# Cross-attention in a decoder layer: the two key chunks of the exponentials are added on GpSimd, half the ones products go, and the maxima are transposed into another bank

### What does this kernel compute?

```python
qh = (q @ Wq + bq).reshape(B, LQ, 16, 32).transpose(0, 2, 1, 3)
kh = (k @ Wk + bk).reshape(B, LKV, 16, 32).transpose(0, 2, 1, 3)
vh = (v @ Wv + bv).reshape(B, LKV, 16, 32).transpose(0, 2, 1, 3)
scores = jnp.einsum('bhqd,bhkd->bhqk', qh, kh) * scale
attn = jax.nn.softmax(scores, axis=-1)
out = jnp.einsum('bhqk,bhkd->bhqd', attn, vh)
concat = out.transpose(0, 2, 1, 3).reshape(B, LQ, D_MODEL)
return concat @ Wo + bo
```

### What was edited?

GpSimd adds the two key chunks of the exponentials of each group into a new tile `both` (two buffers), and the ones products read the sum, one product for each head instead of two. They are issued one group later than the products with the values (the last group's between the two halves of the key projection). Each group gets a bank of its own for its outputs (4 to 7, before 4 and 5), so the input's transposes move to banks 0 and 1. The maxima are transposed into bank 2 instead of bank 0, and their transposition no longer waits for the low queries. A slot of `pt` is rewritten after the value products and after the addition. The context is held in one buffer instead of two, its high part is made after the sixth exponential, and its low part stands behind the first addition in GpSimd's order. VectorE's division of the last group comes behind the low part of the input, and ScalarE's order behind the exponentials changes with it. The reciprocal is written into `o`, without a tile of its own.

```diff
+        both = [sb(f"both{i}", [P, GH, L]) for i in range(2)]
             def transpose_x(b, par):
-                    after(pe, vs, b, back=1)
+                    after(pe, exps, b, back=2)
+                    after(pe, q_los, b, back=1)
             def project_keys(b, j):
-                after(pe, outs, b, GROUPS - 1 + j, 2)
+                after(pe, outs, b, j + 1, 2)
             def project_values(b, c):
-                after(pe, xt_los, b)
+                after(pe, cx_los, b)
+                after(pe, outs, b, c + 3, 2)
+                after(pe, vs, b, back=1)
-            def weigh(b, par, g):
+            def weigh(b, par, g, newest):
                 after(pe, exps, b, GH * (g + 1))
-                for left, lhs in ((0, v[par]), (L, None)):
-                    for c in range(NC):
-                        for j in range(GH):
-                            h = GH * g + j
-                            last = pe.matmul(bank[4 + g % 2][j * DH:(j + 1) * DH, left:left + L],
-                                             ones[:, :] if lhs is None else lhs[:, c, h * DH:(h + 1) * DH],
-                                             pt[:, h % SLOTS, c * L:(c + 1) * L], start=c == 0, stop=c == NC - 1)
+                for c in range(NC):
+                    for j in range(GH):
+                        h = GH * g + j
+                        last = pe.matmul(bank[4 + g][j * DH:(j + 1) * DH, 0:L], v[par][:, c, h * DH:(h + 1) * DH],
+                                         pt[:, h % SLOTS, c * L:(c + 1) * L], start=c == 0, stop=c == NC - 1)
+                last.then_inc(av_mm.sem, 1)
+
+            def weight_sums(b, g):
+                after(pe, boths, b, g + 1)
+                for j in range(GH):
+                    last = pe.matmul(bank[4 + g][j * DH:(j + 1) * DH, L:2 * L], ones[:, :], both[g % 2][:, j, :], start=True, stop=True)
                 last.then_inc(pv_mm.sem, 1)
-            def transpose_max(b, newest):
+            def transpose_max(b):
                 after(pe, maxes, b)
-                after(pe, q_los, newest)
                 for c in range(NC):
-                    last = pe.transpose(bank[0][0:H2, c * P:(c + 1) * P], mx[:, c, :], ident[:, :])
+                    last = pe.transpose(bank[2][0:H2, c * P:(c + 1) * P], mx[:, c, :], ident[:, :])
...
                 for g in range(1, GROUPS):
                     for j in range(GH):
                         scores(b, par, g * GH + j, ahead)
-                    weigh(b, par, g - 1)
-                weigh(b, par, GROUPS - 1)
+                    weigh(b, par, g - 1, plus(b, 1) if ahead else b)
+                    if g > 1:
+                        weight_sums(b, g - 2)
+                weigh(b, par, GROUPS - 1, plus(b, 1) if ahead else b)
+                weight_sums(b, GROUPS - 2)
...
                     if ahead > 1:
                         project_keys(mb_, j)
+                    if j == 0:
+                        weight_sums(b, GROUPS - 1)
...
             def exponent(b, h):
                 if h % GH == 0:
-                    after(act, pv_mm, b, (g - 1) if g >= 2 else GROUPS + g - 1, 0 if g >= 2 else 1)
+                    after(act, av_mm, b, (g - 1) if g >= 2 else GROUPS + g - 1, 0 if g >= 2 else 1)
+                    after(act, boths, b, (g - 1) if g >= 2 else GROUPS + g - 1, 0 if g >= 2 else 1)
...
                     exponent(b, h)
-                    if h == H2 - GH - 1 and ahead > 1:
+                    if h == GH + 1 and ahead > 1:
                         context_high(mb_, par)
-                    if h == H2 - 3:
+                    if h == H2 - 1:
                         out_high(b, 0)
...
-                for g in range(GROUPS):
+                for g in range(GROUPS - 1):
                     normalize(b, g)
...
                 if ahead > 1:
                     x_low(mb_)
+                normalize(b, GROUPS - 1)
                 some(range(2, 4))
...
+            def both_chunks(b, g):
+                after(pool, exps, b, GH * (g + 1))
+                after(pool, pv_mm, b, (g - 1) if g >= 2 else GROUPS + g - 1, 0 if g >= 2 else 1)
+                first = GH * g % SLOTS
+                chunks = pt[:, first:first + GH, :]
+                pool.tensor_tensor(both[g % 2][:, :, :], chunks[:, :, 0:L], chunks[:, :, L:2 * L], ALU.add).then_inc(boths.sem, 1)
...
             def step(b, par, ahead):
+                both_chunks(b, 0)
                 if ahead > 1:
                     context_low(plus(b, 2), par)
+                for g in range(1, GROUPS):
+                    both_chunks(b, g)
                 for g in range(GROUPS):
                     out_low(b, g)
```

More of the change, by code:

```diff
@@ L1161, in cross_layer @@
         bv = sb("bv", [P, KT])
-        bv_rows = sb("bv_rows", [P, KT, P])
         bo = sb("bo", [P, D])
         xr = [sb(f"xr{i}", [P, NC, D]) for i in range(2)]
-        cx = [sb(f"cx{i}", [P, CT, L]) for i in range(2)]
+        cx = sb("cx", [P, CT, L])
         cx_hi = sb("cx_hi", [P, CT, L], F32R)
@@ L1182, in cross_layer @@
         pt = sb("pt", [P, SLOTS, NC * L])
-        rec = sb("rec", [P, L])
+        both = [sb(f"both{i}", [P, GH, L]) for i in range(2)]
+        bv_rows = both[0][:, :, :].rearrange("p h n -> p (h n)")[:, 0:KT * P].rearrange("p (k n) -> p k n", k=KT)
         o = sb("o", [P, GROUPS, L])
@@ L1200, in cross_layer @@
         st_mm = sig("st_mm", H2)
+        av_mm = sig("av_mm", GROUPS)
         pv_mm = sig("pv_mm", GROUPS)
@@ L1221, in cross_layer @@
         cx_los = sig("cx_los", 1)
+        boths = sig("boths", GROUPS)
         o_los = sig("o_los", GROUPS)
@@ L1266, in load @@
             def load(b, par):
-                after(sp, cx_los, b, back=2)
-                sp.dma_start(cx[par][:, :, :], io["ctxt"][index(b)].rearrange("(k p) t -> p k t", p=P)).then_inc(cx_in[par], 16)
+                after(sp, cx_los, b, back=1)
+                sp.dma_start(cx[:, :, :], io["ctxt"][index(b)].rearrange("(k p) t -> p k t", p=P)).then_inc(cx_in[par], 16)
                 after(sp, x_bo, b, back=2)
@@ L1340, in _ @@
         def _(pe):
-            for x in (xt_mm, k_mm, q_mm, v_mm, sm_mm, st_mm, pv_mm, mt_mm, wo_mm):
+            for x in (xt_mm, k_mm, q_mm, v_mm, sm_mm, st_mm, av_mm, pv_mm, mt_mm, wo_mm):
                 x.open(pe)
@@ L1346, in transpose_x @@
                 for j in range(2):
-                    after(pe, vs, b, back=1)
+                    after(pe, exps, b, back=2)
+                    after(pe, q_los, b, back=1)
                     for k in (2 * j, 2 * j + 1):
                         for c in range(NC):
-                            last = pe.transpose(bank[6 + j][:, (k % 2) * L + c * P:(k % 2) * L + (c + 1) * P],
+                            last = pe.transpose(bank[j][:, (k % 2) * L + c * P:(k % 2) * L + (c + 1) * P],
                                                 xr[par][:, c, k * P:(k + 1) * P], ident[:, :])
@@ L1414, in scores @@
                 last.then_inc(st_mm.sem, 1)
-            def weigh(b, par, g):
+            def weigh(b, par, g, newest):
                 after(pe, exps, b, GH * (g + 1))
-                after(pe, vs, b)
+                after(pe, vs, newest)
                 if g >= 2:
-                    after(pe, outs, b, g - 1)
+                    after(pe, outs, b, g + 1, 1)
                 else:
                     after(pe, y_s, b, 4, 1)
-                for left, lhs in ((0, v[par]), (L, None)):
-                    for c in range(NC):
-                        for j in range(GH):
-                            h = GH * g + j
-                            last = pe.matmul(bank[4 + g % 2][j * DH:(j + 1) * DH, left:left + L],
-                                             ones[:, :] if lhs is None else lhs[:, c, h * DH:(h + 1) * DH],
-                                             pt[:, h % SLOTS, c * L:(c + 1) * L], start=c == 0, stop=c == NC - 1)
+                for c in range(NC):
[8 more added lines that the diff above has]
+                    last = pe.matmul(bank[4 + g][j * DH:(j + 1) * DH, L:2 * L], ones[:, :], both[g % 2][:, j, :], start=True, stop=True)
                 last.then_inc(pv_mm.sem, 1)
-            def transpose_max(b, newest):
+            def transpose_max(b):
                 after(pe, maxes, b)
-                after(pe, q_los, newest)
                 for c in range(NC):
-                    last = pe.transpose(bank[0][0:H2, c * P:(c + 1) * P], mx[:, c, :], ident[:, :])
+                    last = pe.transpose(bank[2][0:H2, c * P:(c + 1) * P], mx[:, c, :], ident[:, :])
                 last.then_inc(mt_mm.sem, 1)
@@ L1447, in project_out @@
                     if ahead and k == KT - 3:
-                        transpose_max(plus(b, 1), newest)
+                        transpose_max(plus(b, 1))
                 last.then_inc(wo_mm.sem, 1)
@@ L1477, in _ @@
                 scores_for_max((0, 0), 0, h)
-            transpose_max((0, 0), (0, 1))
+            transpose_max((0, 0))
             pe.wait_ge(w_los, 5)
```

(35 more changed lines are left out.)

### Where does the old version spend its time?

How to read it: one execution, slowest core, us unless ns; L and a number is a source line. 1 busy time by engine, 2 the same in 40 slices (tenths; PEclk the granted TensorE clock), 3 DMA queues, 4 the chain that set the end, 5 groups by cost and what they waited for, 6 DMA issues and landing times. The chain is left out here.

```text
span 1927.5 us, 40124 instructions
## 1 busy us (share of the span) xinstructions
PE 1788.4 (93%) x14248; PEld 1489.0 (77%) x14248; DVE 1158.9 (60%) x2059; ACT 698.8 (36%) x1450; POOL 468.6 (24%) x552
## 2 busy tenths in 40 slices
PE   3999999999999997689999999999869999999998
PEld 2778888888888875567787777777558989889896
DVE  5576777777777764367777777777644233333323
ACT  6444445544444431434434434443331111111111
POOL 3234444444444331212312222221200000000000
PEclk8899999999999997889999999999879999999999
DMA  4111121111111110735455444544160110101010
GB/s 137 23 32 46 50 57 41 41 42 42 41 41 55 43 43 12 215 84 139 110 126 125 122 122 123 128 114 116 46 215 23 43 44 22 44 22 44 22 44 22
DMA packets 165801, 137.68 MB, mean 71 GB/s; under 512 B 65136, under 2 KB 135792, under 8 KB 165744
## 3 DMA queue, kind: packets, MB, share of 16 engines
q1 hardware_dynamic: 165744, 136.93, 25.8%
HBM read 57.70 MB, written 28.31 MB: 45 GB/s over the span
## 5 line engine op out<-in xcount | busy, mean ns | idle before, releaser
L92 PE MATMUL f_bank<-f_xt_hi,f_w 128*128 128x256 f32 x1024 | 292.3, 285 | 1.8 <-DVE f_xt_lo L2003 1.8
L94 PE MATMUL f_bank<-f_xt_hi,f_w 128*128 128x256 f32 x1024 | 290.2, 283 | 0.0
L93 PE MATMUL f_bank<-f_xt_lo,f_w 128*128 128x256 f32 x1024 | 288.6, 282 | 0.0
L2013 DVE TENSOR_SCALAR f_hq<-f_bank,f_b 128x256 fp8e4<-128x256 f32 x128 | 61.8, 483 | 253.0 <-ACT f_hq L1969 252.3
L1969 ACT ACTIVATE f_hq<-f_bank,f_b 128x256 fp8e4<-128x256 f32 x128 | 60.5, 473 | 402.6 <-PE f_bank L94 402.6
L92 PEld LDWEIGHTS f_bank<-f_xt_hi,f_w 128*128 128x128 f32 x1024 | 193.9, 189 | 3.9 <-issue 2.1
L93 PEld LDWEIGHTS f_bank<-f_xt_lo,f_w 128*128 128x128 f32 x1024 | 194.6, 190 | 0.4
L94 PEld LDWEIGHTS f_bank<-f_xt_hi,f_w 128*128 128x128 f32 x1024 | 192.6, 188 | 0.0
L1645 DVE TENSOR_REDUCE c_mx<-c_bank 128x2 f32<-128x512 f32 x256 | 164.9, 686 | 36.8 <-PE c_bank L1395 36.8
L1560 ACT ACTIVATE c_pt<-c_bank 128x512 f32<-128x512 f32 x256 | 132.2, 615 | 89.6 <-PE c_bank L1412 89.6
L1660 DVE RECIPROCAL c_rec<-c_bank 128x256 f32<-128x256 f32 x64 | 112.5, 1758 | 53.9 <-PE c_bank L1428 52.3
(11 more groups left out here) (225 smaller groups left out, 4514.7 us busy)
## 6 DMA issues: line engine op xcount, KB each, us to landing
c_kst<-c_k_hi SPq DMA_DIRECT2D x128, 128.0 KB, 2.3
c_qst<-c_q_hi SPq DMA_DIRECT2D x128, 128.0 KB, 3.4
d_xt<-in_xt SPq DMA_DIRECT2D x16, 518.0 KB, 4.5
d_xn<-in_x SPq DMA_DIRECT2D x16, 512.0 KB, 3.6
x_scratch<-d_xn SPq DMA_DIRECT2D x16, 512.0 KB, 2.8
c_xr<-x_scratch SPq DMA_DIRECT2D x16, 512.0 KB, 4.7
c_kst<-c_k_lo SPq DMA_DIRECT2D x64, 128.0 KB, 2.3
c_qst<-c_q_lo SPq DMA_DIRECT2D x64, 128.0 KB, 3.2
```

The lines of the kernel that those rows point to most:

```text
L92: pe.matmul(out, lhi, rhi, start=first, stop=False)
L93: pe.matmul(out, lhi, rlo, start=False, stop=False)
L94: return pe.matmul(out, llo, rhi, start=False, stop=last)
L2013: dve.tensor_scalar(hq[:, par, m, :], bank[j % 4][:, L:2 * L], b1[:, m:m + 1], 0.0, ALU.add, ALU.max, saturate=False)\
```

### How fast was the old version?

| | |
|---|---|
| median of 3 runs | 1929.85 us (1929.76 to 1930.85) |
| profiled execution | 1929.35 us, span 1927.5 us |
| TensorE matmul busy over the span | 1788.4 us (93%) |
| VectorE busy | 1158.9 us (60%) |
| ScalarE busy | 698.8 us (36%) |
| GpSimd busy | 468.6 us (24%) |

### What did the forecast say?

The prediction took TensorE to set the pace, VectorE close behind. Each step ends 2.4 us later less 0.7 us for the transposition: 1.7 us, 24 us over 14 steps, giving 1953 us, between 1920 and 1970 us.

### Did it help?

The kernel now needs 0.84% more time.

The changed kernel takes 1944.88 us (median of 4 runs, 1943.72 to 1946.11) against 1929.8 us before (1927.83 to 1930.85): ratio 1.0084, 95% interval [1.0072, 1.0097]. It is slower by 0.84%, or 15 us.

The account below looks back on a forecast made before the run.

Parts of the forecast that it names:

- TensorE sets the pace: In a full cross-attention step, TensorE was taken as the limit, busy 35.67 of 36.71 us, with VectorE close behind.
- TensorE saves 2 us a step and then waits them away: Halved ones products save TensorE about 0.5 us a group, 2 us a step, lost again waiting for VectorE's maxima.
- the fourth group of exponentials waits for the second addition: These exponentials overwrite what GpSimd's second addition still reads, so they end near 1066.2 rather than 1065.0.
- An addition of 2.6 us: Each of four added GpSimd additions of 128x1024 a step was counted at 2.6 us; the nearest form took 2.73.
- the third reciprocal starts 2.4 us later: On VectorE, after the fourth group's products and third sum, it starts near 1067.6 instead of 1065.20.
- the step ends as much later less the transposition: Each full step ends 2.4 us later less 0.7 us for the transposition: 1.7 us, 24 us over 14 steps.
- The path that was named: GpSimd's additions and context low part delay the fourth group's exponentials, then its products, third sum and third reciprocal, by 2.4 us.
- the transposition gives 0.6 to 0.7 us a step: The transposition of the maxima no longer waits for the low queries, saving 0.6 to 0.7 us a step.
- The last two steps: Steps after the 14 full ones, called shorter; the forecast sum of 24 us counted only the 14.

### Why was the prediction right in its direction and too large in its size?

The main cause, outright: in the middle of a step the pace is VectorE's and not TensorE's. From the first division to the eighth of the step's sixteen score maxima VectorE has 16.3 us of work and, in the changed kernel, only 1.6 us of gaps (25.24 less 7.34 is 17.9), and TensorE's next scores wait for those maxima. The change takes about 1.7 us a step from TensorE (a group's ones products take 0.62 to 0.64 us instead of 1.05), which VectorE does not hand on, and starts VectorE's divisions 2.17 us later (7.34 instead of 5.17 us into the step), because GpSimd's additions and the order on TensorE deliver the softmax sums later. The eighth maximum ends 1.88 us later, the transposition of the maxima without its wait gives 0.74 us back, and the step grows from 36.71 to 37.85 us.

How that 1.88 us splits was measured by undoing it, one thing after the other. Moving the context's low part out from between the first two additions, with no work left out, brought the eighth maximum 1.01 us sooner and the kernel from 1944.88 to 1934.26 us. Putting the ones products ahead of the next group's value products as well brought it 0.87 us sooner still, to the place it had before the change, and the kernel to 1920.19 us, below the 1929.65 us that the kernel before took beside it. Taking 0.81 us from one reciprocal of VectorE took 0.82 us from the step shown. And the saving on TensorE is worth nothing even in the best of these orders: with the additions the 14 full steps took 504.40 us, and 503.24 in the kernel before with the transposition's change alone.

Point by point:

- That TensorE sets the pace, being busy 35.67 of 36.71 us: so it does behind those maxima, where the rest of the step takes 12.6 us in every kernel without the transposition's wait. Ahead of that its busy time hides waits: four score products count as 1.10 us busy where they wait for maxima, and as 0.64 us where they don't.
- That TensorE saves 2 us a step and then waits them away: right, with 1.7 us for the 2. In the step shown TensorE waits 1.59 us for the late exponentials and 0.53 and 0.27 us for maxima.
- That the fourth group of exponentials waits for the second addition: right; ScalarE waits 1.71 us. Those exponentials end at 1068.37, 11.48 us into the step, 0.56 us later than before; forecast was 1.2.
- An addition of 2.6 us: too much; it took 2.38 us. The forecast rested on a mean of 2.73 us for the same shape in another layer: ten of those sixteen took 2.35 to 2.40 us, and six, each beside a `TENSOR_SCALAR` of VectorE, 3.3 us. The Trainium skill (GPSIMD Engine Reference, Elementwise — side-by-side cycle accounting) gives 4.5 us for an fp32 addition of 2048 elements; half of that, 2.25 us, is an estimate that the trace comes near with 2.38.
- That the third reciprocal starts 2.4 us later, and the step ends as much later less the transposition: the term that was mis-sized. It started 2.17 us later, and the eighth maximum ended 1.88 us later, since VectorE loses 0.3 us less in small gaps from there on: the product starts 1.79 instead of 1.88 us behind the start of the third reciprocal, and the next instruction 0.35 instead of 0.53 us behind the start of that product. The step therefore grew by 1.14 us and not by 1.7.
- That 2.17 came so near to 2.4 is in part luck. The exponentials were 0.6 us less late than forecast, and from their end to the third reciprocal it took 1.78 us and not 1.4. The path that was named is the one that holds the third reciprocal in the changed kernel, where VectorE waits 0.88 us for the third sum. But with the low part moved, when ScalarE's wait had fallen to 0.47 us, the third reciprocal came only 1.0 of the 2.17 us sooner.
- What holds the rest is the first division, which the forecast did not look at. It, too, was held back 2.17 us, and with the low part moved VectorE went from it to the third reciprocal with gaps of 0.28 and 0.19 us only. With additions of half the size the kernel still took 1932.21 us, because the first division did not start any sooner; with the ones products ahead of the value products it started 0.86 us sooner, and with the additions taken out 2.10 us.
- That the transposition gives 0.6 to 0.7 us a step: right; 0.74 us in the changed kernel. Alone on the kernel before it brought 1917.99 us against 1928.26, 10 us.
- The last two steps, which the sum left out: they grew too, by 2.6 us.
- The division put off behind the input's low part was not what cost the time: with that order kept and the additions taken out, the kernel took 1926.83 us, like the kernel before. In that kernel the eighth maximum came 0.63 us later than before, about what the transposition gave.

### What carries over to other kernels?

An engine with the highest busy share isn't the one to relieve at every point of a step: look, in the stretch concerned, for the engine that the others wait for, and ask when its first piece of work there gets its input. Work handed to another engine adds a link ahead of that; the order of its queue can matter as much as the amount of work: here moving one instruction of 1.3 to 1.5 us from ahead of an urgent one gave back as much in the steps as halving all four additions. And when a change has several parts, time the one that needs none of the others: here the transposition alone, a few lines, was 0.5% faster, while the whole change was 0.8% slower.

### What did the runs show of the hardware?

A VectorE `TENSOR_SCALAR` of 128x512 in fp32, which reads and writes SBUF, took 0.55 us before and 2.61 us in the changed kernel, where a GpSimd addition had started 0.07 us ahead of it; it ended 0.28 us after the addition. With an addition of 1.28 us it took 1.50 us. The GpSimd instruction that started while the drawn-out scaling still ran took 0.2 us longer than its like, 1.47 instead of 1.28 us. VectorE's reciprocals, which read PSUM, kept their 1.76 us beside additions. The Trainium skill (SBUF — State Buffer, Who interferes with whom) says that the two engines share a pair of ports as an exclusive lock, which a `tensor_scalar` in its two-port mode needs for the whole instruction; the trace agrees with it, at 2.61 against 0.55 us. Here it cost nothing, since VectorE was idle behind it (1.51 us) until the first sums came.
